# A recurrent scan step whose state update is split in two parts, with TensorE waiting for each part where it uses it

### What is the reference?

```python
def step(h, inp):                      # 2048 steps, one after the other
    x_t, z_t = inp
    pred_x = h @ Wr.T + br
    error = x_t - pred_x
    h_new = decay_factor * h + one_minus * (z_t * error)
    return (h_new, h_new)
_, ys = jax.lax.scan(step, h0, (x_t_first, z_t_first))
...
# around it: layer norm and modulation, z = sigmoid(x @ Wg.T + bg),
# then norm(y) @ Wo.T, a residual, a second layer norm, and
# an FFN (1024 -> 4096 -> 1024) with fake-quantized weights and a LoRA part
```

### Which lines change?

The semaphore `s_y` gets a companion `s_ya`. The state update is done for pieces 0 to 4 (160 of the 256 columns: transpose, drain, two scans), which raises `s_ya`, and then for pieces 5 to 7 (96 columns, again a transpose, a drain and two scans), which raises `s_y`. TensorE waits for `s_ya` ahead of piece 0 and for `s_y` ahead of piece 5. GpSimd's copy still waits for `s_y`.

```diff
+KA = 5
...
-        ve.transpose(s_tp[:, 16:272], ps_sc[:, o:o + 256])
-        ve.drain()
-        for g in range(2):
-            ve.tensor_tensor_scan(y_s[:, cur + 16 * g:cur + 16 * g + 16],
-                                  s_tp[:, g:g + 241:16], s_cst[:, 16 * g:16 * g + 16],
-                                  0.0, ALU.mult, ALU.add).then_inc(s_y, 1)
+        for k0, k1, sem in ((0, KA, s_ya), (KA, KC, s_y)):
+            ve.transpose(s_tp[:, 16 + 32 * k0:16 + 32 * k1], ps_sc[:, o + 32 * k0:o + 32 * k1])
+            ve.drain()
+            for g in range(2):
+                ve.tensor_tensor_scan(y_s[:, cur + 16 * g + 2 * k0:cur + 16 * g + 2 * k1],
+                                      s_tp[:, g + 32 * k0:g + 32 * k1 - 15:16],
+                                      s_cst[:, 16 * g + 2 * k0:16 * g + 2 * k1],
+                                      0.0, ALU.mult, ALU.add).then_inc(sem, 1)
         ve.drain()
...
-        ve.tensor_copy(y_s[:, 0:32], uv_st[:, 0:32])
+        ve.tensor_copy(y_s[:, 0:32], uv_st[:, 0:32]).then_inc(s_ya, 2)
         ve.drain().then_inc(s_y, 2)
...
         for k in range(KC):
             if k == 0:
+                te.wait_ge(s_ya, 2 * t)
+            if k == KA:
                 te.wait_ge(s_y, 2 * t)
```

More of the change, by code:

```diff
@@ L411, in build_program @@
     mxc = h3[:, 4096:4352].bitcast(F32)
-    s_y, s_mm, s_hist = S("s_y"), S("s_mm"), S("s_hist")
+    s_y, s_ya, s_mm, s_hist = S("s_y"), S("s_ya"), S("s_mm"), S("s_hist")
     s_gx, s_gs, s_gv, s_gd, s_gm, s_gn, s_gt, s_ge = (
```

### Where does the old version spend its time?

The page is one execution under the profiler, slowest core; times in us unless marked ns, Lnnn a source line. Parts: engine busy times, 40 slices in busy tenths (PEclk is TensorE's granted clock), DMA queues, the critical chain, the costliest instruction groups (busy, mean ns, idle before and its releaser), DMA issues.

```text
span 5192.7 us, 202341 instructions; the slowest of 8 cores (5167.7 to 5192.7 us)
## 1 busy us (share of the span) xinstructions
PE 4419.5 (85%) x81180; PEld 2805.0 (54%) x81180; DVE 2709.1 (52%) x10871; ACT 1375.8 (26%) x2136; POOL 1280.3 (25%) x2672
## 2 busy tenths in 40 slices
PE   6758877898989898898989898888989898988976
PEld 1335554655556565655555565656555565656543
DVE  1457755555555555555555555555555555555510
ACT  1020356222222222222222222322222222322033
POOL 1121233213141313222131313222131413132112
PEclk9889999999999999999999999999999999999988
DMA  7224366130403122131304132221304031221244
GB/s 217 80 82 130 107 201 170 55 104 26 129 23 100 59 76 83 51 92 43 112 23 124 34 88 71 64 79 51 108 23 127 28 98 61 69 87 51 87 141 147
DMA packets 227346, 454.64 MB, mean 88 GB/s; under 512 B 55664, under 2 KB 56304, under 8 KB 223280
## 3 DMA queue, kind: packets, MB, share of 16 engines
q1 hardware_dynamic: 221312, 416.14, 26.3%
q0 software_dynamic: 5104, 25.55, 1.7%
HBM read 407.56 MB, written 33.55 MB: 85 GB/s over the span
## 4 chain that ended last, share of the span: by engine, by line
PE 61%; DVE 15%; issue 7%; DMA 4%; DVEq 3%; ACT 3%; POOLq 1%; ACTq 0%; POOL 0%; SPq 0%
PE ps_sc L1008 38%; PE ps_f L1108 9%; DVE s_tp L740 8%; PE ps_p L1131 8%; DVE y_s L743 5%; DMA xg<-x 2%; PE ps_p L1073 2%; DVEq L746 2%; PE ps_f L1034 2%; PE ps_f L1110 1%; DVE s_dec L732 1%; PE ps_f L1076 1%; ACT sfc L922 1%; DVEq L741 1%; DMA wring<-wqpr_h 0%
## 5 line engine op out<-in xcount | busy, mean ns | idle before, releaser
L1008 PE MATMUL ps_sc<-wrT,y_s 128*2 128x256 bf16 x65504 | 2173.2, 274 | 541.7 <-DVE y_s L743 473.7
L1008 PEld LDWEIGHTS ps_sc<-wrT,y_s 128*2 128x2 bf16 x65504 | 1467.0, 84 | 1283.0 <-issue 1136.4
L740 DVE STREAM_TRANSPOSE s_tp<-ps_sc 128x256 f32<-128x256 f32 x2047 | 921.5, 450 | 1405.7 <-PE ps_sc L1008 1383.7
L560 POOL TENSOR_SCALAR y_fm<-y_s 128x16 bf16<-128x16 bf16 x2048 | 531.4, 260 | 3280.4 <-DVE y_s L743 3238.2
L743 DVE TENSOR_TENSOR_SCAN y_s<-s_tp,s_cst 128x16 bf16<-128x16 f32 x4094 | 650.6, 201 | 162.5 <-issue 13.3
L1155 PE MATMUL ps_sc<-wrT,wgT 128*128 128x256 bf16 x4656 | 646.0, 275 | 0.0
L1108 PE MATMUL ps_f<-actT,wring 128*128 128x256 bf16 x4096 | 535.3, 275 | 18.5 <-ACT sfc L922 16.2
L736 DVE TENSOR_TENSOR s_cst<-s_dec,uv_st 128x32 f32<-128x32 f32 x2047 | 449.9, 220 | 161.9 <-issue 11.2
L732 DVE TENSOR_TENSOR s_dec<-y_s,dec 128x32 f32<-128x32 bf16 x2047 | 437.9, 214 | 182.6 <-issue 10.3
L1131 PE MATMUL ps_p<-wring,h 128*128 128x512 bf16 x2048 | 528.4, 385 | 4.8 <-DMA wring<-wqpr_h 4.8
L1155 PEld LDWEIGHTS ps_sc<-wrT,wgT 128*128 128x128 bf16 x4656 | 392.9, 98 | 210.6 <-issue 173.7
(11 more groups left out here) (186 smaller groups left out, 2542.3 us busy)
## 6 DMA issues: line engine op xcount, KB each, us to landing
wring<-wqfc_h SPq DMA_DIRECT2D x512, 256.0 KB, 3.0
wring<-wqpr_h SPq DMA_DIRECT2D x512, 256.0 KB, 2.9
h<-W_fc SPq DMA_DIRECT2D x64, 512.0 KB, 3.9
h<-W_proj SPq DMA_DIRECT2D x64, 512.0 KB, 3.9
wmodf<-wmod POOLq DMA_DIRECT2D x24, 1024.0 KB, 7.3
xg<-x SPq DMA_DIRECT2D x32, 512.0 KB, 3.9
x<-x SPq DMA_DIRECT2D x32, 512.0 KB, 3.5
out<-x SPq DMA_DIRECT2D x32, 512.0 KB, 3.0
```

What stands on the lines that cost most here:

```text
L560: gp.tensor_scalar(y_fm[:, h0:h0 + 16], y_s[:, 32 * (t % 4) + 1:32 * (t % 4) + 32:2], 1.0, None, op0=ALU.mult).then_inc(s_hist, 1)
L740: ve.transpose(s_tp[:, 16:272], ps_sc[:, o:o + 256])
L1008: mm = te.matmul(ps_sc[32 * j:32 * j + 2, o:o + 256], y_s[:, yk:yk + 17:16], wrT[:, k * D + 256 * j:k * D + 256 * (j + 1)], start=(k == 0) ...
```

### How fast was the old version?

| what | value |
|---|---|
| the profiled execution, its time | 5194.26 us |
| its span (slowest core) | 5192.7 us |
| spans of the 8 cores | 5167.7 to 5192.7 us |
| TensorE matmul busy | 4419.5 us (85%) |
| VectorE busy | 2709.1 us (52%) |
| GpSimd busy | 1280.3 us (25%) |
| step matmuls (L1008), first to last start | 319.2 to 4952.0 us |
| TensorE idle before L1008, put down to the scans (L743) | 473.7 us, 996 times |
| transpose L740 | x2047, 450 ns each |
| scans L743 | x4094, 201 ns mean |
| constants L732 and L736 | x2047 each, 214 and 220 ns mean |
| maximum of the first stage L683 (330 to 580 us) | x115, 686 ns mean |
| granted TensorE clock, mean of the slowest core | 0.975 |

### What did the forecast say?

The prediction took a 2.12 us loop of transpose, scans, matmuls and next transpose through two engines as the bound. From 5211 us it took 120 saved, added 50 (first stage) and 100 (GpSimd delays): 5240 us, range 5100 to 5370 us.

### What happened to the run time?

Change in run time: +0.97%.

The changed kernel took 5246.08 us (median of 11 runs, 5227.66 to 5289.42), the kernel before 5195.4 us in 10 runs (5178.85 to 5252.02). The ratio of the comparable runs is 1.0097, with a 95% interval of 1.0071 to 1.0123: slower by 1.0%, about 51 us. All rows of after are those of core 4 (span 5236.6 us, clock 0.970), which stand beside core 4 of before (5192.7 us, 0.975).

What follows compares the result with a forecast made beforehand.

Steps and rivals of the forecast that it cites:

- The bounding loop: Undisturbed steps, first to last: transpose, scans, matmuls and next transpose through two engines take 2.12 us, whatever unit lies behind.
- The first part is ready 0.11 us earlier: Start of each step's matmuls: transposing 160 columns takes about 0.34 us, so TensorE may start 0.11 us earlier.
- TensorE's wait for the second part (at piece 5) keeps up to half of the gain: Step's matmuls: second part costs VectorE 0.62 us against 0.66 us for 20 matmuls; 0.06 us saved per undisturbed step.
- the predicted 120 us: Whole run: 0.06 us saved per undisturbed step, counted over 2047 steps.
- VectorE's idle time per step shrinks to 0.15 us, and the first stage loses 50 us: VectorE's list grows 0.5 us per step; in the first stage about 0.4 us is lost on some 120 steps.
- GpSimd's delays are absorbed less often, 100 us: Steps where GpSimd works on large tiles: scans last up to 1.3 us instead of 0.19 us, costing 100 us more.
- The sum, 5240 us,: Whole kernel: 5211 - 120 + 50 + 100, about 5240 us.
- The other side: Whole run: second wait never binds, GpSimd's delays stay, 0.11 us kept on 1900 steps, less 50 us: 5055 us.
- The clock: Rival in the experiments, whole run: lower granted TensorE clock, about 0.972 after against 0.977 before, spreads the loss; no chance given.

### Why was the prediction right, and which of its steps missed?

**The main cause of the measured +1.0%:** the split gives VectorE about 0.4 us more per step than before (from the transpose's start, its last scan ends after 1.19 us instead of 0.81), and its idle time in an undisturbed step falls from 0.76 to 0.26 us. In the first stage, where VectorE also takes a maximum in each step, it became the bound: 2.38 us instead of 2.11 us per step, 37.5 us of a total of 44 us over all steps. In the later stages the loss where VectorE is delayed or has other duties (8.6 us per stage of 128 steps) eats the gain of the other steps (8.4 us). With the state updated whole during the first stage the kernel took 0.9988 of the time before (0.9944 to 1.0032), and its cores got back 36 of the 42 us that the change had cost them. With VectorE's extra operations and TensorE's second wait put into the kernel before, without the early start, it took about 5424 us, 1.046 times the time before.

**The bounding loop** (transpose, scans, matmuls, next transpose, 2.12 us whatever unit follows): right for the kernel before. In the changed kernel it is right only for part of the steps. In those with an FFN unit of nine 256-column matmuls behind the step's own, TensorE becomes the bound itself (after the change, core 4's step matmuls start at 1911.79, 1913.85 and 1915.92 us, with the unit's nine between them): some 30 positions of each stage fell only from 2.11 to about 2.07 us.

**The first part is ready 0.11 us earlier:** right. The matmuls start 0.12 us earlier. The transposes of 160 and 96 columns were put at 0.34 and 0.26 us with 0.19 us of each fixed; that premise gives 0.35 and 0.29 us (0.19 us plus 0.26 us times the share of the 256 columns), and 0.350 and 0.267 us were measured.

**TensorE's wait for the second part (at piece 5) keeps up to half of the gain, so 0.06 us are saved per undisturbed step:** this is the step that missed, in size. The wait kept nothing there: the 32 matmuls took 1.05 us as before and the step fell from 2.12 to 1.99 us, twice the saving. The second part is ready 0.50 us after the first, not 0.62 us, since its transpose starts while the first part's scans are finishing (0.17 us after they started, where they last 0.26 us). The other side of that comparison was off too: the 21st matmul starts 0.54 us after the first, not 0.66 us. The gain of the run came out near the predicted 120 us all the same, as the shorter positions give 8.4 us per stage, 110 us over 13 stages. That is luck: twice the saving, in fewer steps.

**VectorE's idle time per step shrinks to 0.15 us, and the first stage loses 50 us:** right in kind; 0.26 us are left and the loss is 37.5 us, since VectorE needed 0.38 us more per step, not 0.5 us, for the reason just given.

**GpSimd's delays are absorbed less often, 100 us:** about right in size, and shown for a third of it. The steps that became longer add 8.6 us per stage, 112 us over 13 stages. With GpSimd's two gate operations cut to 16 of 128 positions, the seven steps per stage with a gate product, which the change had made 2.7 us longer, became 0.6 us shorter, and the change no longer cost anything measurable (0.9936 against 0.994 of the time before). The rest stayed longer in that experiment. By the timelines another 3.1 us lie beside GpSimd's other large operations and 2.7 us in steps where VectorE has small operations of its own, in part beside a GpSimd operation too. The prediction had no term for such duties outside the first stage. No run took these two groups away, so their causes are argued from where they lie.

**The sum, 5240 us,** lies 6 us from the measured 5246 us, and part of that is luck. It starts from 5211 us, the median of the two runs known then, where ten runs gave 5195 us, so the forecast change was +30 us and the measured one +51 us. Two parts had no term: the second stage, 8.8 us longer for a reason that no run shows, and the last one, 4.7 us shorter.

VectorE's constants, which read two SBUF operands, went from 0.19 to 0.87 us beside GpSimd's 1.34 us product, and single scans, which read two as well, went up to 1.30 us, while the 2047 transposes of before, which read PSUM, stayed between 436 and 452 ns. By the Trainium skill, "SBUF — State Buffer", section "SBUF: two separate sides", GpSimd and a VectorE operation with two SBUF inputs share one port pair as an exclusive lock, which the first holds for its whole instruction. The trace agrees on which operations are delayed. It doesn't show a lock held to the end: both times the delayed operation ended 0.43 us before the product's recorded end, and the recorded spans of GpSimd are rough.

**The other side** (the full 0.11 us kept on 1900 steps with GpSimd's delays unchanged, 5055 us) asked for undisturbed steps of 2.0 us, which came, and for unchanged delays, which did not come.

**The clock** is a side term at most: the same changed kernel, on cores of one run, took 5277.8 us at 0.937 and 5236.6 us at 0.970, which is about 6 us for the 0.005 by which the undisturbed clocks of before and after differ. This is an estimate from two cores. The run with the first stage updated whole gave 36 us back at an unchanged clock (0.972).

### What carries over to other kernels?

Splitting an update so that the consumer can start on its first part shortens the loop by the part that is taken off, here 0.12 us, but pays the fixed cost of each small operation again, here 0.38 us in all on the engine that does it. Before such a split, compare the gain with what the idle time of that engine absorbs today: extra duties in some stages, and waits for an engine with which it shares a resource. Splitting only in the stages where the idle time is there avoids the largest loss, but here it did no better than break even (0.9988, 0.9944 to 1.0032). The mean busy share (52% here) doesn't tell where the idle time is.

### What did the runs show of the hardware?

Much of the time of VectorE's small operations doesn't depend on their size. Transposes from PSUM of 256, 160 and 96 columns took 450, 350 and 267 ns, and a pair of scans over 16, 10 and 6 columns took 0.28, 0.26 and 0.24 us; cutting the scans from 16 to 6 columns saves 0.04 us. The Trainium skill, "VectorE: DVE Perf Modes", section "The TRN2 errata — SBUF-src ops pay a fixed extra latency per instruction", says that VectorE's operations that read SBUF are slower by a fixed cost per instruction, which many small ones pay again each time. The scans, which read SBUF, are in line with it.

An operation added behind the signal on an engine that is 52% busy, with 0.26 us of idle time left in an undisturbed step, still cost 12.1 us in each of the 13 later stages of 289 us. Its idle time was in use as a buffer, against another engine's delays and against its own extra duties.
